# Adjacency turned inside the hypergraph stage's setup, row-sum degrees, a fence added by a matrix product, a blend read from PSUM

## What was changed

The separate adjacency stage goes. Its loads, transposes, copies and counts stand in the setup of pair 0, in the buffers of the later weighted tiles, and the copies write the tile that the hypergraph stage reads, so it isn't loaded back from HBM (it is still stored for the later stages). Five of the eight counts stand between steps of the setup. Degrees are row sums by ScalarE, inverted as eight numbers a partition, and spread by eight products of ones with diagonals instead of two rows of products with the adjacency. Part of the weights is issued from ScalarE's queue. The fence (0 or -1e30) is added to the node scores by a product with the identity, the leaky form is s + relu(-0.8 s), and its sum and maximum are one pass. The share's Tanh stays in PSUM, the blend works on halves, and the gap's half and the second summand go into two products of the turning back. For the last pair VectorE centres and scales the output, and x is loaded again without a wait.

```diff
-def transpose_adjacency(nc, bank, io, adjT_dram, weighted):
...
+        adj = weighted
+        ones = elu1[0][:, 0:P]
+        vectors = elu1[1][:, 0:2 * C].rearrange("p (i c) -> p i c", c=C)
+        along = elu1[1][:, 2 * C:4 * C].rearrange("p (i c) -> p i c", c=C)
+        odd, diagonals, unused = shifted[1], shifted[2], reluv[0]
...
+        BY_VECTOR = (0, 2)
+
+        def ring(t):
+
+            return (ps_c, ps_g)[t % 2]
...
+                for t in range(NT):
+                    sp.dma_start(adj[t][:, :], io["adj"][t * P:(t + 1) * P, :]).then_inc(e[f"a_loaded{t}"], 16)
...
+                for t in range(NT):
+                    cols = slice(t * P, (t + 1) * P)
+                    sp.wait_ge(*((e["a_copied_vector"], t // 2 + 1) if t in BY_VECTOR else (e["a_copied_scalar"], t + 1 - min(t // 2 + 1, len(BY_VECTOR)))))
+                    sp.dma_start(adjT_dram.rearrange("(t p) n -> p t n", p=P)[:, :, cols], adjT[:, :, cols]).then_inc(e["a_stored"], 16)
...
+                    nc.tensor.matmul(own_bank(s, h)[:, :], spread2[:, 0, :], xT[:, half_cols(h)], start=True, stop=False)
+                    nc.tensor.matmul(own_bank(s, h)[:, :], ident[:, :], fenceT[:, half_cols(h)], start=False, stop=True).then_inc(e["h_s_ready"], 1)
...
-                def degrees(m):
-
-                    if m == 0:
-                        pe.wait_ge(e["h_adj_loaded"], 16)
-                        pe.wait_ge(e["h_ones_ready"], 1)
+                def turn_adj(t):
+                    pe.wait_ge(e[f"a_loaded{t}"], 16)
+                    if t >= 2:
+                        before = t - 2
+                        pe.wait_ge(*((e["a_copied_vector"], before // 2 + 1) if before in BY_VECTOR else
+                                     (e["a_copied_scalar"], before + 1 - min(before // 2 + 1, len(BY_VECTOR)))))
+                    for m in range(NT):
+                        mm = nc.tensor.transpose(ring(t)[:, m * P:(m + 1) * P], adj[t][:, m * P:(m + 1) * P], ident[:, :])
+                    mm.then_inc(e["a_transposed"], 1)
+
+                def degrees():
+
+                    pe.wait_ge(e["h_diag_ready"], NT)
+                    pe.wait_ge(e["a_copied_scalar"], NT - len(BY_VECTOR))
                     for t in range(NT):
-                        mm = nc.tensor.matmul(ps_g[:, half_cols(m)], ones, adjT[:, t, half_cols(m)], start=(t == 0), stop=(t == NT - 1))
+                        mm = nc.tensor.matmul(ps_c[:, t * P:(t + 1) * P], ones, diagonals[:, t * P:(t + 1) * P], start=True, stop=True)
                     mm.then_inc(e["h_deg_ready"], 1)
...
-                        mm = nc.tensor.matmul(post_bank(r, h)[:, t * P:(t + 1) * P], outT[:, at:at + P], perm[:, :], start=True, stop=True)
+                        nc.tensor.matmul(post_bank(r, h)[:, t * P:(t + 1) * P], outT[:, at:at + P], perm_half[:, :], start=True, stop=False)
+                        mm = nc.tensor.matmul(post_bank(r, h)[:, t * P:(t + 1) * P], indT[r % 2][:, at:at + P], perm[:, :], start=False, stop=True)
...
-                DIFFERENCES = {30: (0, 0, 1), 31: (0, 1, 2), 32: (0, 3, 1), 42: (1, 0, 1), 43: (1, 1, 2), 44: (1, 3, 1)}
+                DIFFERENCES = {30: (0, 0, 1), 31: (0, 1, 2), 32: (0, 3, 1), 44: (1, 0, 1), 45: (1, 1, 2), 46: (1, 3, 1)}
...
+                    if i == 4:
+                        for t in range(NT):
+                            turn_adj(t)
                     setup_at(0, i)
-                    if i == 28 or i == 36:
-                        degrees((i - 28) // 8)
+                    if i == 24:
+                        degrees()
+                pe.wait_ge(e["a_counted"], NT)
+                nc.tensor.matmul(ps_g[:, 0:NT], ones, odd_edges[:, :], start=True, stop=True).then_inc(e["a_total_ready"], 1)
...
+                def copy_adj(t):
+                    act.wait_ge(e["a_transposed"], t + 1)
+                    nc.scalar.activation(adjT[:, :, t * P:(t + 1) * P], tiles(ring(t)[:, :]), ACT.Copy).then_inc(e["a_copied_scalar"], 1)
+
+                def row_degree(t):
+                    act.wait_ge(e[f"a_loaded{t}"], 16)
+                    if t >= 1:
+                        act.wait_ge(e["h_degree"], t)
+                    nc.scalar.activation(unused[:, :], adj[t][:, :], ACT.Copy, accum_out=degree[:, t:t + 1]).then_inc(e["h_degree"], 1)
...
-                        nc.scalar.activation(logits[:, half_cols(h)], own_bank(s, h)[:, :], ACT.Copy, scale=0.2).then_inc(e["h_s_scaled"], 1)
+                        nc.scalar.activation(logits[:, half_cols(h)], own_bank(s, h)[:, :], ACT.Relu, scale=-0.8).then_inc(e["h_s_fallen"], 1)
...
-                    nc.scalar.activation(d_tanh[:, half_cols(h)], post_bank(r, h)[:, :], ACT.Tanh).then_inc(e["h_d_tanh"], 1)
+                    nc.scalar.activation(post_bank(r, h)[:, :], post_bank(r, h)[:, :], ACT.Tanh).then_inc(e["h_d_tanh"], 1)
...
+                    nc.scalar.dma_start(W_twice[half, :], io["L0_gnn_W"]).then_inc(e["h_w_loaded"], 16)
+                    nc.scalar.dma_start(W_diag[half, half], io["L0_gnn_W"]).then_inc(e["h_w_loaded"], 16)
+                    nc.scalar.dma_start(by_quad(Wind_quads[half, :])[:, :, k, :],
+                                        io["L0_gnn_W_ind"].rearrange("c (g j) -> c g j", g=QUADS)).then_inc(e["h_w_loaded"], 16)
...
+                for i in range(4):
+                    setup_at(0, i)
+                for t in range(NT):
+                    row_degree(t)
+                    if t not in BY_VECTOR:
+                        copy_adj(t)
                 act.wait_ge(e["h_w_loaded"], WEIGHTS)
-                for i in range(C):
+                for i in range(4, C):
                     setup_at(0, i)
+                    if i == 26:
+                        act.wait_ge(e["h_deg_ready"], 1)
+                        nc.scalar.activation(inv_degree[:, :], ps_c[:, :], ACT.Copy).then_inc(e["h_deg_used"], 1)
...
+                def count_odd(t):
+                    dve.wait_ge(e[f"a_loaded{t}"], 16)
+                    if t >= 1:
+                        dve.wait_ge(e["a_counted"], t)
+                    nc.vector.scalar_tensor_tensor(odd[:, :], adj[t][:, :], 0.0, adj[t][:, :], ALU.not_equal, ALU.not_equal).then_inc(e["a_odd_ready"], 1)
+                    dve.wait_ge(e["a_odd_ready"], t + 1)
+                    nc.vector.tensor_reduce(odd_edges[:, t:t + 1], odd[:, :], AX.X, ALU.add).then_inc(e["a_counted"], 1)
+
+                def copy_adj(t):
+                    dve.wait_ge(e["a_transposed"], t + 1)
+                    nc.vector.tensor_copy(adjT[:, :, t * P:(t + 1) * P], tiles(ring(t)[:, :])).then_inc(e["a_copied_vector"], 1)
+
+                dve.wait_ge(e["h_H_loaded"], 32)
+                nc.vector.tensor_scalar(fence_rows[:, :, :], H_rows[:, :, 0, :], 0.0, FENCE, ALU.is_le, ALU.mult)
+                dve.wait_ge(e["h_HT_ready"], 1)
+                nc.vector.tensor_scalar(fenceT[:, :], ps_e[:, :], 0.0, FENCE, ALU.is_le, ALU.mult)
+                for t in range(3):
+                    count_odd(t)
+                    if t in BY_VECTOR:
+                        copy_adj(t)
...
-                        nc.vector.tensor_tensor(logits[:, half_cols(h)], own_bank(s, h)[:, :], logits[:, half_cols(h)], ALU.max).then_inc(e["h_s_leaky"], 1)
+                        dve.wait_ge(e["h_s_fallen"], 2 * s + h + 1)
+                        nc.vector.tensor_tensor_reduce(out=logits[:, half_cols(h)], in0=own_bank(s, h)[:, :], in1=logits[:, half_cols(h)], scale=1.0, scalar=LOWEST,
+                                                       op0=ALU.add, op1=ALU.max, accum_out=row_max[:, h:h + 1]).then_inc(e["h_s_leaky"], 1)
                     if i == 9:
                         dve.wait_ge(e["h_s_leaky"], 2 * (s + 1))
-                        link(nc.vector.tensor_tensor_reduce(out=logits, in0=logits, in1=fenceT[:, :], scale=1.0, scalar=LOWEST,
-                                                            op0=ALU.add, op1=ALU.max, accum_out=row_max[:, :]))
-                        nc.vector.tensor_scalar(neg_max[:, :], row_max[:, :], -1.0, None, ALU.mult).then_inc(e["h_a_masked"], 1)
+                        nc.vector.tensor_reduce(neg_max[:, :], row_max[:, :], AX.X, ALU.max, negate=True).then_inc(e["h_a_masked"], 1)
...
+                COUNTED_AT = {10: 3, 21: 4, 26: 5, 31: 6, 38: 7}
...
-                def blend(r):
-                    dve.wait_ge(e["h_d_tanh"], 2 * (r + 1))
+                def blend(r, h):
                     dve.wait_ge(e["h_gap_ready"], r + 1)
-                    link(nc.vector.scalar_tensor_tensor(outT[:, :], d_tanh[:, :], 1.0, outT[:, :], ALU.add, ALU.mult))
-
-                def blended(r):
-                    nc.vector.scalar_tensor_tensor(outT[:, :], outT[:, :], 0.5, indT[r % 2][:, :], ALU.mult, ALU.add).then_inc(e["h_o_ready"], 1)
+                    dve.wait_ge(e["h_d_tanh"], 2 * r + h + 1)
+                    nc.vector.scalar_tensor_tensor(outT[:, half_cols(h)], post_bank(r, h)[:, :], 1.0, outT[:, half_cols(h)],
```

(117 more changed lines are left out.)

41 lines of the change are left out of this document (13 added, 28 removed).

## The program it belongs to

```python
def _L0_gnn_ref(x, H, adj, nhid, W, W_ind, a_node, a_gn, a_ge, fcW, fcb, av):
    h = x @ W
    s = leaky_relu(h @ a_node, 0.2)
    logits = where(H.T[None, :, :] > 0, s[:, None, :], NEG)
    alpha = softmax(logits, axis=-1)
    agg = einsum('ben,bnf->bef', alpha, h)
    beta = sigmoid((h @ a_gn)[:, None, :] + (agg @ a_ge)[:, :, None])
    all_he = beta[..., None] * h[:, None, :, :] + (1.0 - beta[..., None]) * agg[:, :, None, :]
    deg = maximum(adj.sum(-1), 1.0)[:, None]
    industry = einsum('nm,bmf->bnf', adj / deg, x @ W_ind)
    all_he = elu(all_he)
    he = elu(agg)
    se = tanh(he @ fcW + fcb) @ av
    coefs1 = softmax(where(H[None] > 0, se[:, None, :], NEG), axis=-1)
    g = einsum('bne,benf->bnf', coefs1, all_he)
    pair = stack([industry, g], axis=2)
    coefs2 = softmax(tanh(pair @ fcW + fcb) @ av, axis=-1)
    return einsum('bnk,bnkf->bnf', coefs2, pair)
x = layernorm(x + _L0_gnn_ref(x, ...))
```

## The kernel as it stood

| what | before |
|---|---|
| median of three runs (lowest, highest) | 3166.23 us (3164.46, 3173.4) |
| profiled execution: time, span | 3175.47 us, 3173.6 us |
| PE / VectorE / ScalarE / GpSimd busy, share of the span | 86% / 77% / 63% / 59% |
| adjacency stage, up to the first instruction behind its barrier | 0 to 32.3 us |
| setup of pair 0, up to the first shift | 32.3 to 116.8 us |
| loop of 256 turns, up to the last weighting's end | 116.8 to 886.4 us |
| tail, up to the store's issue | 886.4 to 923.6 us |
| a stretch of the loop, 320 to 512 us: PE, VectorE, ScalarE, GpSimd busy | 153.9, 172.8, 155.7, 162.4 of 192 us |
| granted TensorE clock, 0 to 32 / 32 to 119 / 320 to 512 / 895 to 945 us, share of full speed | 0.81 / 0.70 / 0.97 / 0.62 |

### Its profile

The page is one execution under the profiler, slowest core; times in us unless marked ns, Lnnn a source line. Parts: engine busy times, 40 slices in busy tenths (PEclk is TensorE's granted clock), DMA queues, the critical chain, the costliest instruction groups (busy, mean ns, idle before and its releaser), DMA issues. The chain is left out here.

```text
span 3173.6 us, 66602 instructions
## 1 busy us (share of the span) xinstructions
PE 2733.9 (86%) x27775; PEld 1205.5 (38%) x27775; DVE 2449.0 (77%) x2722; ACT 1985.3 (63%) x2728; POOL 1863.7 (59%) x1417
## 2 busy tenths in 40 slices
PE   3878878878737999999999999999999759599997
PEld 2211212111113444444444444444444347474443
DVE  4689998988827899888998989999889611331998
ACT  1578888878716887887877878788788611130110
POOL 0489888888725767767777776776766523210000
PEclk6989999999868999999999999999999969789999
DMA  5000000000022002020010201002010130310000
GB/s 183 7 1 7 1 7 7 7 7 1 7 83 35 2 2 35 2 38 2 16 25 2 39 2 28 13 2 39 2 22 2 18 93 1 69 53 0 4 10 14
DMA packets 179876, 70.54 MB, mean 22 GB/s; under 512 B 164978, under 2 KB 174450, under 8 KB 179570
## 3 DMA queue, kind: packets, MB, share of 16 engines
q1 hardware_dynamic: 179570, 66.22, 9.8%
HBM read 51.52 MB, written 14.68 MB: 21 GB/s over the span
## 5 line engine op out<-in xcount | busy, mean ns | idle before, releaser
L1483 DVE CUSTOM_DVE_ANT_0 g_tile<-g_ps_s,g_fence 128x1024 f32<-128x1024 f32 x576 | 705.0, 1224 | 163.6 <-PE g_ps_s L1180 104.6
L1495 DVE STREAM_TRANSPOSE g_turned<-g_tile 128x1024 f32<-128x1024 f32 x576 | 714.5, 1241 | 13.9 <-POOL g_tile L1443 12.5
L1443 POOL TENSOR_TENSOR g_tile<-g_tile,g_row_inv 128x1024 f32<-128x1024 f32 x360 | 681.7, 1894 | 28.3
L1310 ACT ACTIVATE g_tile<-g_tile,g_least 128x1024 f32<-128x1024 f32 x576 | 656.8, 1142 | 38.6 <-DVE g_least L1483 38.6
L393 POOL TENSOR_TENSOR h_weighted<-h_elu,h_coef 128x1024 f32<-128x1024 f32 x256 | 605.6, 2371 | 124.4 <-DVE h_elu L928 113.0
L1180 PE MATMUL g_ps_s<-g_x_fold,g_query 64*128 64x512 f32 x2048 | 578.4, 644 | 17.1 <-DVE g_least L1483 16.0
L1437 POOL TENSOR_TENSOR g_row_inv<-g_row_sum,g_minus_one 128x1 f32<-128x1 f32 x576 | 317.1, 554 | 466.0 <-ACT g_tile L1310 465.8
L1211 PE MATMUL g_ps_m<-g_turned,g_x_value 32*64 32x256 f32 x16384 | 523.5, 382 | 0.0
L1211 PEld LDWEIGHTS g_ps_m<-g_turned,g_x_value 32*64 32x64 f32 x16384 | 334.8, 131 | 285.3 <-issue 225.2
L594 PE MATMUL h_ps_c<-h_hT,h_pick 64*64 64x512 f32 x2048 | 295.4, 648 | 160.3 <-DVE h_shifted L910 160.1
L910 DVE SCALAR_TENSOR_TENSOR h_shifted<-h_ps_c,h_agg,h_beta 128x1024 f32<-128x1024 f32 x256 | 327.5, 1279 | 55.1 <-PE h_ps_c L594 46.3
(11 more groups left out here) (328 smaller groups left out, 3180.4 us busy)
## 6 DMA issues: line engine op xcount, KB each, us to landing
g_x_value<-x SPq DMA_DIRECT2D x32, 256.0 KB, 6.1
g_h_value<-g_hidden SPq DMA_DIRECT2D x32, 256.0 KB, 5.9
a_adj<-in_adj SPq DMA_DIRECT2D x8, 512.0 KB, 7.8
adjT<-a_adjT SPq DMA_DIRECT2D x8, 512.0 KB
h_adjT<-adjT SPq DMA_DIRECT2D x1, 4096.0 KB, 17.5
g_graph<-in_adj SPq DMA_DIRECT2D x1, 4096.0 KB
c_adjT<-adjT SPq DMA_DIRECT2D x1, 4096.0 KB, 14.1
k_adjT<-adjT SPq DMA_DIRECT2D x1, 4096.0 KB
```

The lines of the kernel that those rows point to most:

```text
L1310: nc.scalar.activation(tile[k][:, :], tile[k][:, :], ACT.Exp, bias=least[k][:, :], scale=-1.0, accum_out=row_sum[k][:, :]).then_inc(e["g_p ...
L1443: nc.gpsimd.tensor_tensor(tile[k][:, :], tile[k][:, :], row_inv[k][:, :].broadcast_to([P, N]), ALU.mult).then_inc(e["g_scaled_pool"], 1)
L1483: nc.vector.tensor_tensor_reduce(out=tile[k][:, :], in0=ps_s[n % 2][:, :], in1=fence[:, i, :], scale=1.0, scalar=-LOWEST, op0=ALU.add, op1 ...
L1495: nc.vector.transpose(turned[index(u) % 2][:, :, i, :], tile[n % SLOTS][:, :].rearrange("p (m n) -> p m n", n=ROWS)).then_inc(e["g_turned" ...
```

## Timing with the edit

Run time went down by 1.3%.

The changed kernel takes 3129.94 us (median of 4 runs, 3128.05 to 3131.33) against 3169.82 us before (4 runs, 3164.46 to 3177.5): a ratio of 0.9869, interval 0.9851 to 0.9886, or 40 us less. The profiled executions have spans of 3129.5 and 3173.6 us. That of the kernel before took 5.7 us more than its median and that of the changed one 1.4 more, so the profiles show 4 us more of a gain than the medians.

A forecast was written before the change was run, and what follows sets the result against it. Setup was taken as one chain of short steps with no engine full, the loop as set mostly by VectorE. 3166 us minus 36 (setup) minus 9 (loop) plus 1 (tail) gave 3122, range 3106 to 3140.

The forecast's parts named there:

- Scores at about 33, minus 31: Merged setup: loads start at once, so node scores start at about 33 us instead of 63.75, removing 31 us.
- From the scores to the first shift, net minus 5: Setup's rest, 53 us before: small diagonal products replace degree products holding the chain some 10 us; with additions, net minus 5.
- The counting between steps adds 3: Setup, from node scores to first shift: the counting put between steps adds 3 us.
- The fence on PE adds 2 to the setup: Setup, from node scores to first shift: the fence on PE adds about 2 us at the lower clock.
- Loop minus 9, VectorE saves 15 and PE gives back 3 a pair: Loop: VectorE saves about 5 us a pair, 15 over three; PE's added work counts 3 a pair: minus 9.
- Tail plus 1: Tail: blend ends 1.8 us earlier, turning back (about 2 us a half) doubles on PE, norm saves 1.5: plus 1.

## Afterwards

### Why the prediction held in sum, and which of its steps did not

The measured 3129.94 us lies within the 3106 to 3140 forecast, 8 us above the likeliest 3122. Half of the 8 us is the starting point: the sum was taken from 3166 us, and the kernel before, timed beside the changed one, had a median of 3169.82. The main cause of the 40 us is the adjacency stage merged into the setup: it starts the node scores at 32.6 us in place of 63.7. With the loop and tail parts made alone and the stage left as it was, the kernel took 3152.88 us, 14 less than the kernel before beside it (3167.14), and in the profiles its attention stage started 13.2 us earlier; the merging brought the other 31.7 of 44.9.

In part the sum held by luck. In the profiles the rest of the setup gained 3.9 us less than forecast, and the loop and the tail 1.6 and 3.2 more, so the misses cancelled.

- "Scores at about 33, minus 31": right. Transposes, counts, sums and constants of the first 32 us overlap with the loads, and the scores start at 32.6. What ended last was a load of a weight, issued behind the adjacency's: VectorE waited for it until 23.9 us and then had 8.5 us of constants to compute.
- "From the scores to the first shift, net minus 5": wrong, and the largest miss. That stretch went from 53.1 to 52.0 us. The degree products were priced only by the time that they held the chain. They also kept TensorE busy, and with them gone it stood idle for 7.7 us while GpSimd and ScalarE worked on the coefficients. The following steps, 39 instructions of PE between short waits, then ran at a granted clock of 0.50 (1.2 GHz) in place of 1.00 (2.4 GHz), and took 16.5 us in place of 10.6. With eight useless products put into that gap they took 10.8 us, at 1.00, and the first shift came 4.1 us earlier, 1.4 of it from an earlier start of the scores. So 9 us of products that nobody reads made the setup shorter.
- "The counting between steps adds 3": near, at 2.5. With these counts left out the first shift came 3.1 us earlier, of which 0.6 was an earlier start of the scores. 1.8 of it is GpSimd's: two passes of 1.9 us took 2.8, held by counts that read SBUF twice.
- "The fence on PE adds 2 to the setup" (the 0 or -1e30 that a product now adds to the scores): wrong in sign. It ended the row maximum 0.9 us later, counted from the start of the scores, but brought PE's clock up for the products behind it. With the loop and tail parts, and so the fence's product, put alone into the kernel before, the stretch from the scores to the first shift took 49.8 us in place of 53.1; with the fence alone undone in the changed kernel it took 53.3 in place of 52.0.
- "Loop minus 9, VectorE saves 15 and PE gives back 3 a pair": the sum was near, 773.3 to 762.7 us, but it is made of other parts. With the blend alone undone, its two passes back in SBUF and one product of turning back, the loop took 772.1 us: the changed blend brought 9.4, nearly all that VectorE's passes shrank by (3.3 us in each of three pairs). 2.4 of the 3.3 are a pass given to PE and 0.9 a pass that reads PSUM beside GpSimd's; they weren't tried apart. With the fence alone undone the loop took 759.0, against 761.8 to 763.2 in three kernels with the fence on PE and an equal loop: the fence by PE brought nothing, though it freed VectorE of a pass of 2.0 to 2.4 us. In 30 us at the start of the second pair VectorE waited 4.7 us for PE's spreads with the fence on PE (in the kernel with the useless products) and 2.2 with it undone. The flat 3 us a pair for PE's work hid that one part pays whole and the other not at all. VectorE is the fullest engine of the loop as an average, but in turns 4 to 14 of a pair, where the setup of the next pair and the neighbour sums stand between the spreads, its waits end at PE. The blend's 9.4 us don't make up all of the 10.6 by which the loop shrank; the rest is open.
- "Tail plus 1": the tail shrank by 2.2 us, 38.5 to 36.3. The half blend ended 0.8 us sooner behind the last sum, where 1.8 was forecast, the norm's passes on VectorE saved 1.4, and twice the products of turning back took no longer: 16 in 3.8 us at a clock of 0.50 before, 32 in 3.8 us at 1.00 after. The forecast had doubled the time at the low clock. Before, PE had been idle for 3.3 us ahead of them; after, for 1.5 us.

The two rows of busy time by stretch of the tail's turning back, before and then after, carry the last point:

```profile
908.10:912.00 3.90, 3.75 (x16) 3.49 (x16) 0.74 (x2) 0.00 (x0) 0.00 (x0) 0.50 0.00 0
```

```profile
864.40:868.30 3.90, 3.84 (x32) 3.65 (x32) 0.69 (x2) 0.00 (x0) 0.00 (x0) 1.00 0.00 0
```

Left open: why the unchanged attention stage took 1651.8 us in one profile and 1656.7 in another; why the loop took 766.0 us with the loop and tail parts alone and 762.7 with the merged setup too; whether the fence by PE costs the loop anything; and whether undoing the fence, taking the counts out of the chain and keeping PE busy in the gap add up, as the three weren't tried together.

### What to carry to other kernels

A stage of its own with a barrier and a round trip through HBM can cost its whole length when the next stage's setup is a chain of short steps with idle engines (here 31.1 of 32.3 us); put its work into those gaps, and don't let a VectorE pass with two inputs in SBUF start just before a pass of GpSimd that reads SBUF. Before work is taken off TensorE, look at the granted clock of what comes behind it: short products after a gap can lose by the clock much of what the removed ones cost. Moving a pass from the fullest engine to another is worth what the waits at that very place say, not what the shares over the loop say, so test each such move alone. And before a single wait is read as the cost of an edit, look at the clock there in other profiles of the same code.

### What the runs showed of the hardware that was not expected

- Removing two products of 8.83 us from PE made the 39 instructions of PE behind them take 12.8 us in place of 6.9, at a granted clock of 0.50 in place of 1.00. With 9.2 us of unused products ahead of them they ran at 1.00 again.
- Twice the number of products of 128 columns took the same 3.8 us where PE was idle for 1.5 us ahead of them in place of 3.3, at a granted clock of 1.00 in place of 0.50.
- A VectorE pass with both inputs in SBUF took 2.33 to 2.43 us in the loop and 1.23 in the tail (1024 columns), and 1165 against 230 ns for 64 columns. The same arithmetic on two halves with one operand in PSUM took 1.4 in both places.
- It works the other way too: GpSimd's pass over 1024 columns took 2.8 us in place of 1.9 where a VectorE pass with two SBUF inputs had started just before it.
- At turn 11 of the second pair PE's granted clock was 0.50 in the profile of one kernel and 1.00 in that of another with the same loop; VectorE's wait there was 1.97 us against 0.89.
